# Embedding table and half of the projection weight in one load, scaled by chunks on ScalarE

## What was changed

The host lays the embedding table and the first 256 columns of the projection weight side by side, so that each partition reads one run of 6 KB, and one load of 768 KB brings both; the second half keeps its own load. The multiplication by the norm weight moves from VectorE, where it was one operation, to ScalarE, one operation for each of the four chunks, and TensorE waits for each chunk by itself. The four products of zeros between the ids and the projection are left out.

```diff
--- before.py
+++ after.py
@@ -34,9 +34,9 @@
 WARM_UP = 6
 
 
-def tower_program(nc, ids, embT, cols, rows, projT, wqkvT, woT, gate_up, down_left, down_right, out):
+def tower_program(nc, ids, embT_projT, cols, rows, projT, wqkvT, woT, gate_up, down_left, down_right, out):
     T = out.shape[0]
-    DC = embT.shape[1]
+    DC = projT.shape[1]
     D = DC * P
     TB = T // P
     EXPERTS, HALVES, _, _, _, HALF = gate_up.shape
@@ -57,7 +57,7 @@
     GATE_COLS = DC * 2 * (HALF + EXPERTS)
     WIDE = max(GATE_COLS, CHUNKS * max(OUT_COLS))
     SCALE = float(D) ** -0.5
-    assert embT.shape[2] == P and T % P == 0 and HALF * SPP == CHUNKS * P and D == BANK and T == DC * BANK
+    assert embT_projT.shape[1] == DC * (P + D // 2) and T % P == 0 and HALF * SPP == CHUNKS * P and D == BANK and T == DC * BANK
     assert sum(OUT_COLS) == D and len(PIECES) == DC
 
     NW, BQKV, GW = 0, DC, DC + 3 * DC
@@ -88,8 +88,9 @@
 
 
         wv, wq, wk = (chunks_of(raw[:, i, 0:DC * D]) for i in range(1, RAW))
-        proj_half = [chunks_of(raw[:, 0, n * DC * HW:(n + 1) * DC * HW]) for n in range(2)]
-        embT_sb, embT_w = (chunks_of(raw[:, i, DC * D:DC * D + DC * P]) for i in range(2))
+        EMB = DC * P
+        proj_half = [chunks_of(raw[:, 0, EMB + n * DC * HW:EMB + (n + 1) * DC * HW]) for n in range(2)]
+        embT_sb, embT_w = chunks_of(raw[:, 0, 0:EMB]), chunks_of(raw[:, 1, DC * D:DC * D + EMB])
         wqkv_hi, wqkv_lo = (
             [chunks_of(t[:, :, :].rearrange("p c v -> p (c v)")[:, 0:DC * D]),
              chunks_of(t[:, :, :].rearrange("p c v -> p (c v)")[:, DC * D:2 * DC * D]),
@@ -191,8 +192,8 @@
         assert TB == 16
 
 
-        ids_in, cols_in, rows_in, embT_in = (sem(n) for n in ("ids_in", "cols_in", "rows_in", "embT_in"))
-        proj_in = [sem(f"proj_in{n}") for n in range(2)]
+        ids_in, cols_in, rows_in, embT_proj_in = (sem(n) for n in ("ids_in", "cols_in", "rows_in", "embT_proj_in"))
+        proj_in = sem("proj_in")
         wv_in, wq_in, wk_in, wo_in = (sem(n) for n in ("wv_in", "wq_in", "wk_in", "wo_in"))
         raw_in = [sem(f"raw_in{i}") for i in range(RAW)]
 
@@ -263,9 +264,9 @@
         @block.sync
         def _(sp):
             sp.dma_start(ids_sb[:], ids).then_inc(ids_in, 16)
-            sp.dma_start(embT_sb, embT).then_inc(embT_in, 16)
-            for n in range(2):
-                sp.dma_start(proj_half[n], projT[n]).then_inc(proj_in[n], 16)
+
+            sp.dma_start(raw[:, 0, 0:EMB + DC * HW], embT_projT).then_inc(embT_proj_in, 16)
+            sp.dma_start(proj_half[1], projT).then_inc(proj_in, 16)
             for part, (dst, landed) in enumerate(((wv, wv_in), (wq, wq_in), (wk[:], wk_in))):
                 sp.dma_start(dst, wqkvT[part]).then_inc(landed, 16)
             sp.dma_start(rows_sb[:], rows.to_broadcast([P, rows.shape[1]])).then_inc(rows_in, 16)
@@ -276,7 +277,7 @@
             for u in range(UNITS):
                 if u == 0:
                     sp.wait_ge(projected, 2)
-                    sp.wait_ge(embT_scaled, 1)
+                    sp.wait_ge(embT_scaled, DC)
                     sp.wait_ge(embT_squared, 1)
                 if u in (1, 2):
                     sp.wait_ge(wqkv_hi_done, u * DC)
@@ -366,7 +367,10 @@
                 act.wait_ge(qkv_done, part + 1)
                 act.activation(qkv[:, part], ps_gu[:, part], ACT.Copy, scale=k_x1).then_inc(qkv_ready, 1)
 
-            act.wait_ge(embT_in, 16)
+            act.wait_ge(cols_in, 16)
+            act.wait_ge(embT_proj_in, 16)
+            for c in range(DC):
+                act.activation(embT_w[:, c], embT_sb[:, c], ACT.Copy, scale=cols_sb[:, NW + c:NW + c + 1]).then_inc(embT_scaled, 1)
             act.activation(embT_sq, embT_sb, ACT.Square).then_inc(embT_squared, 1)
             act.wait_ge(consts, 2)
             act.activation(ident_r[:], ident[:], ACT.Copy).then_inc(ident_ready, 1)
@@ -510,11 +514,6 @@
             dve.wait_ge(zeros_ready, 2)
             dve.tensor_scalar(ids_b[0:TB, :], ids_f[:, 1], 0.0, float(P - 1), ALU.max, ALU.min).then_inc(ids_fixed, 1)
 
-            dve.wait_ge(embT_in, 16)
-            dve.wait_ge(cols_in, 16)
-            dve.tensor_tensor(embT_w, embT_sb, cols_sb[:, NW:NW + DC, None].to_broadcast([P, DC, P]),
-                              ALU.mult).then_inc(embT_scaled, 1)
-
             dve.wait_ge(consts, 4)
             for b in range(DC):
                 dve.wait_ge(ids_spread, b + 1)
@@ -527,6 +526,7 @@
             dve.tensor_scalar(absent_wide[:], count[:, 0:1].to_broadcast([P, P]), 0.0, ABSENT / SCALE, ALU.is_equal,
                               ALU.mult).then_inc(absent_widened, 1)
 
+            dve.wait_ge(cols_in, 16)
             dve.tensor_scalar(k_bias, cols_sb[:, BQKV + 2 * DC:BQKV + 3 * DC], SCALE, None, ALU.mult).then_inc(k_bias_ready, 1)
             for n in range(2):
                 dve.wait_ge(projected, n + 1)
@@ -722,13 +722,12 @@
                 if j % 4 == 3:
                     ins.then_inc(ids_spread, 1)
 
-            keep_busy(1, ps_acc)
-            keep_busy(3, ps_acc, HW)
-
-            pe.wait_ge(embT_scaled, 1)
             for n in range(2):
-                pe.wait_ge(proj_in[n], 16)
+                if n == 1:
+                    pe.wait_ge(proj_in, 16)
                 for c in range(DC):
+                    if n == 0:
+                        pe.wait_ge(embT_scaled, c + 1)
                     ins = pe.matmul(ps_h[n], embT_w[:, c], proj_half[n][:, c], start=(c == 0),
                                     stop=(c == DC - 1))
                 ins.then_inc(projected, 1)
@@ -943,13 +942,14 @@
     def column(v):
         return v.reshape(-1, P).T
 
+    proj = chunked(a["L0_tok_proj_weight"].T)
     data = {
         "ids": x.reshape(P, TB).T,
-        "embT": chunked(emb.T),
+        "embT_projT": np.concatenate([chunked(emb.T).reshape(P, -1), proj[:, :, 0:D // 2].reshape(P, -1)], axis=1),
         "cols": np.concatenate([column(a["L0_tok_norm_weight"]), column(bv), column(bq), column(bk),
                                 chunked(a["L0_ffn_gate_w"].T).reshape(P, DC * E)], axis=1),
         "rows": np.concatenate([a["L0_attn_b_out"], a["L0_ffn_gate_b"], a["L0_ffn_expert_bias"]])[None, :],
-        "projT": chunked(a["L0_tok_proj_weight"].T).reshape(P, DC, 2, D // 2).transpose(2, 0, 1, 3),
+        "projT": proj[:, :, D // 2:],
         "wqkvT": np.stack([chunked(w.T) for w in (wv, wq, wk)]),
         "woT": chunked(a["L0_attn_w_out"].T),
```

## The computation

```python
def _L0_tok_ref(input_ids, emb_table, norm_weight, proj_weight):
    hard_emb = emb_table[input_ids - VOCAB_OFFSET]
    hard_emb_norm = rms_norm(hard_emb, norm_weight, EPS)
    proj = jnp.einsum('bsd,ed->bse', hard_emb_norm, proj_weight)
    return rms_norm(proj, None, EPS)
...
h = _L0_tok_ref(x, L0_tok_emb_table, L0_tok_norm_weight, L0_tok_proj_weight)
h = h + _L0_attn_ref(_layernorm(h, axis=-1), L0_attn_w_qkv, L0_attn_b_qkv, L0_attn_w_out, L0_attn_b_out)
h = h + _L0_ffn_ref(_layernorm(h, axis=-1), L0_ffn_gate_w, L0_ffn_gate_b, L0_ffn_expert_bias, L0_ffn_w_gate_up, L0_ffn_w_down)
```

## Where the time went without the edit

| | before |
|---|---|
| median of 3 runs | 146.15 us (145.74 to 146.53) |
| the profiled execution, its own time | 146.16 us |
| its span | 144.6 us |
| TensorE matmul busy | 136.4 us, 94% |
| VectorE busy | 121.6 us, 84% |
| ScalarE busy | 101.8 us, 70% |
| data moved | 44.76 MB, mean 310 GB/s |
| chain that ended last | TensorE 82%, DMA 8%, ScalarE 3% |

### Profiler output for the unedited kernel

The page is one execution under the profiler, slowest core; times in us unless marked ns, Lnnn a source line. Parts: engine busy times, 40 slices in busy tenths (PEclk is TensorE's granted clock), DMA queues, the critical chain, the costliest instruction groups (busy, mean ns, idle before and its releaser), DMA issues.

```text
span 144.6 us, 2532 instructions
## 1 busy us (share of the span) xinstructions
PE 136.4 (94%) x913; PEld 127.1 (88%) x913; DVE 121.6 (84%) x189; ACT 101.8 (70%) x177; POOL 3.4 (2%) x14
## 2 busy tenths in 40 slices
PE   7999899999999999999999999999999999999760
PEld 2775686869999999999999999999999999999650
DVE  2949995988999999999999999999999999722260
ACT  3219926569899888899887789988997788222340
POOL 2000400001000000000000000000000000000000
PEclk9999999999999999999999999999999999999999
DMA  3999999995289898999999899999899950277187
GB/s 98 392 410 377 384 426 432 417 436 237 44 337 381 309 352 318 316 396 380 374 374 327 266 413 371 308 404 402 357 318 330 326 207 0 83 238 252 48 289 256
DMA packets 9067, 44.76 MB, mean 310 GB/s; under 512 B 848, under 2 KB 4960, under 8 KB 5472
## 3 DMA queue, kind: packets, MB, share of 16 engines
q1 hardware_dynamic: 8912, 44.58, 81.3%
q10 hardware_dynamic: 144, 0.02, 0.1%
HBM read 40.41 MB, written 4.19 MB: 309 GB/s over the span
## 4 chain that ended last, share of the span: by engine, by line
PE 82%; DMA 8%; ACT 3%; SPq 2%; issue 1%; DVEq 0%; DVE 0%; ACTq 0%
PE ps_gu L854 40%; PE ps_acc L886 11%; PE ps_x L886 10%; DMA raw<-wqkvT 8%; PE ps_gu L900 3%; PE ps_t L865 3%; PE ps_gu L820 3%; PE ps_gu L757 3%; PE ps_t L900 2%; ACT slot_hi L363 1%; PE ps_acc L775 1%; PE ps_gu L775 1%; PE ps_t L704 1%; PE ps_gu L704 1%; PE ps_t L787 1%
## 5 line engine op out<-in xcount | busy, mean ns | idle before, releaser
L341 ACT ACTIVATE slot_hi<-raw 128x704 fp32r<-128x704 f32 x64 | 46.8, 787 | 0.0
L854 PE MATMUL ps_gu<-slot_hi,x1T_hi 128*128 128x352 f32 x120 | 39.8, 331 | 0.0
L854 PE MATMUL ps_gu<-slot_lo,x1T_hi 128*128 128x352 f32 x120 | 38.9, 324 | 0.0
L854 PE MATMUL ps_gu<-slot_hi,x1T_lo 128*128 128x352 f32 x120 | 38.8, 323 | 0.0
L475 DVE TENSOR_TENSOR slot_lo<-raw,slot_hi 128x1408 fp32r<-128x1408 f32 x24 | 38.1, 1618 | 0.2
L466 DVE TENSOR_TENSOR slot_lo<-raw,slot_hi 128x816 fp32r<-128x816 f32 (+3 forms) x32 | 26.0, 883 | 0.0
L343 ACT ACTIVATE slot_hi<-raw 128x816 fp32r<-128x816 f32 (+3 forms) x32 | 22.7, 782 | 1.8 <-DMA raw<-down_right 1.0
L854 PEld LDWEIGHTS ps_gu<-slot_hi,x1T_hi 128*128 128x128 f32 x120 | 22.6, 188 | 0.1
L854 PEld LDWEIGHTS ps_gu<-slot_hi,x1T_lo 128*128 128x128 f32 x120 | 22.6, 188 | 0.0
L854 PEld LDWEIGHTS ps_gu<-slot_lo,x1T_hi 128*128 128x128 f32 x120 | 22.6, 188 | 0.0
L349 ACT ACTIVATE qkv<-ps_gu,stat 128x352 f32<-128x352 f32 x16 | 8.9, 555 | 7.6 <-PE ps_gu L854 7.6
(11 more groups left out here) (177 smaller groups left out, 222.9 us busy)
## 6 DMA issues: line engine op xcount, KB each, us to landing
raw<-gate_up SPq DMA_DIRECT2D x16, 1408.0 KB, 8.1
raw<-down_left SPq DMA_DIRECT2D x4, 1496.0 KB, 8.9
raw<-down_right SPq DMA_DIRECT2D x4, 1320.0 KB, 8.1
raw<-wqkvT SPq DMA_DIRECT2D x3, 1024.0 KB, 9.8
out<-raw SPq DMA_DIRECT2D x4, 544.0 KB, 3.4
raw<-projT SPq DMA_DIRECT2D x2, 512.0 KB, 4.8
wo<-woT SPq DMA_DIRECT2D x1, 1024.0 KB, 14.4
out<-raw SPq DMA_DIRECT2D x2, 480.0 KB, 3.1
```

Of the source, the lines that this page charges most:

```text
L341: act.activation(gate_part(slot_hi, u)[:, k, :, 0:HALF], gate_raw(u, k), ACT.Copy).then_inc(hi_done, 1)
L854: ins = pe.matmul(ps_gu[:, 2 * (u % 2) + g, 0:HALF], x[:, c], w[:, c, g, 0:HALF], start=(c == 0 and n == 0), stop=(c == DC - 1 and n == 2))
```

## On the chip

Run time went up by 1.9%.

The changed kernel is slower. Its median is 148.75 us (147.09 to 149.27, 6 runs) against 145.70 us (145.52 to 146.53, 6 runs) for the kernel before beside it: a ratio of 1.0189, 95% interval 1.0148 to 1.0229. Five of its six runs took 148.61 us or more, with a mean granted TensorE clock of 0.982 to 0.988, and the sixth took 147.09 us, with a mean clock of 1.000. The profiled execution is one of the five (148.77 us) and has a span of 147.0 us.

The account below looks back on a forecast made before the run. Where the change acts, loads were taken to bound the kernel. Earlier issue (up to 0.46 us) and faster carrying (at most 0.4 us) were counted as 0.4 us: 146.15 - 0.4 = 145.75 us, range 145.1 to 147.1 us.

Parts of the forecast that it names:

- The start of the projection: TensorE's first projection product: joined table lands about 5.4 us, ScalarE pass takes 0.29 us, start near 5.75 us against 5.67 us.
- The products of zeros: On TensorE ahead of the projection: the removed products, 0.72 us of work, held nothing up.
- rival case with 147.6 us: TensorE idles about 0.9 us, its clock falls, projection halves last some 2 us longer; 147.6 us; slower by over 0.5%: 0.18.
- The loads: SyncE's load queue: issues up to 0.46 us earlier, joined load at most 0.4 us faster; 0.4 us counted of 0.86 us.
- the last landing to set the end: wqkvT's last part lands at 15.25 us; the end moves with it if TensorE has finished the projection by then.

## Looking back

### Why the prediction was wrong

The main cause is ScalarE's table load, which the change put on the path that sets the end. The first ScalarE operation of the kernel used to wait for one load, and the profile showed the table load at 1.16 us, ahead of that wait. In the changed kernel the first ScalarE operation waits for two loads, the norm weights and the joined load, and the profile shows the table load at 5.78 us, behind them. Whether the second wait or the other operation moved it was not tried apart. With one tiny ScalarE operation put ahead of the two waits, the table load ran at 1.15 us again and the time went from 148.75 to 146.14 us; with that and the four products of zeros put back it was 145.84 us, against 145.78 us for the kernel before. The late table load cost twice: about 1.3 us by itself, and about 1.6 us through TensorE's clock, which fell while the engine waited for it.

**The start of the projection.** The prediction priced the way from the landing to the first product as one ScalarE pass of 0.29 us, taken from a copy of the same shape, and had the product start at 5.75 us. This is the step that failed. The load landed late by little (the chain had it at 5.71 us, 5.4 us was forecast), but behind it came 1.28 us of table load and 0.41 us for the first chunk (an operation of 0.386 us, not 0.29 us). The first product started at 7.53 us. The table load stood in the profile before, at the start of ScalarE's work; the question to put was what would keep it there. The Trainium skill ("ScalarE: Activation LUTs", section "What ACT_TABLE_LOAD costs") gives about 1283 ns for such a load, and this trace agrees, with 1.28 us at either place.

**The products of zeros.** The prediction said that the four products of zeros that were left out held nothing up, and left a fall of TensorE's clock without them to a rival case with 147.6 us. That they held nothing up was right: before, TensorE waited 0.26 us more behind them for its load. But they were filling time, and what they filled grew: TensorE idled 2.77 us instead of the 0.9 us that the prediction reckoned with, the granted clock fell from 1.00 to 0.50, and the first half took 3.59 us instead of 1.97 us. The mechanism of the rival was right; its cause, the missing products alone, was not. With the table load early and no products of zeros, TensorE idled 0.81 us in the profiled run, the half took 2.00 us, and seven of ten runs were below 146.4 us; the other three took about 147.6 us, without a lower granted clock on record, and why stays open. With the products put back and the table load late, two of four runs were still at 148.7 to 148.9 us. With the whole wait filled by nine products of zeros, the time was 147.15 us: of the loss, 148.75 - 147.15 = 1.6 us was the clock, and the remaining 1.3 us, down to the 145.84 us with the table load early as well, is about the length of the table load.

**The loads.** The prediction counted 0.4 us for earlier landings, out of up to 0.46 us of earlier issue of every later load and up to 0.4 us of faster carrying of the joined one. The joined load was no sooner in than its second part alone had been: it landed at 5.71 us, and before, the first product had started on that part at 5.67 us. The lead of the later issues was lost on the way: SyncE's three issues of the attention weights took 1.86 us instead of 1.41 us, and the last of them left at 3.52 us in both kernels. Why they took longer is not shown. The landings came earlier all the same, by an amount that differs from profile to profile: ScalarE started on the first attention weight at 9.42 us instead of 10.35 us, but at 10.06 us with the table load early, where the last one landed at 15.12 us instead of 15.25 us.

The prediction also took the last landing to set the end as long as TensorE had finished the projection by then. It had, at 12.84 us (9.88 us before), and still the end moved by the projection. What the condition left out is ScalarE's order: it splits the projection's result first and the remaining attention weights behind it, and that splitting began at 15.28 us instead of 12.46 us.

Without the loss a gain of 0.4 us did not show either: with the table load early and the products of zeros in place, the ratio to the kernel before was 0.9999 (0.9981 to 1.0017, so a gain of 0.3 us at the most). In the profile of that kernel the chain of waits has no load on it up to 24 us, since the projection, which now waits for 768 KB and a scaling, started at 6.08 us instead of 5.67 us, and its second half at 7.91 us instead of 7.89 us, behind the first half and no longer behind a load. So the projection can have taken up what the loads gave. It is not shown: that profiled run took 145.70 us and the one of the kernel before 146.16 us, and the runs of the kernel before differ by more than that among themselves (145.29 to 146.66 us).

### What to carry to other kernels

When a change makes another operation the first of ScalarE, or gives the first one a second wait, look where the table load will stand; a tiny operation that waits for nothing late kept it at the start here (1.15 us). Before taking out filler ahead of a dependent stretch on TensorE, work out how long the engine idles after all the other edits: here the granted clock fell to 0.50 behind 2.77 us of it and stayed there for some 3 us. A larger joined load lands later than its first part did (the table at 5.71 us, where VectorE could start on it at 3.85 us before), so what needed only that part must be cheap behind it. And an issue saved on a queue is a gain only if the issues behind it keep the lead: here it was gone three issues later.

### What was not expected of the hardware

The granted clock of the profile is not to be trusted at the start. The kernel before has, in the view of windows (the last column but two is the granted clock):

```profile
0.90:3.60 2.70, 2.69 (x8) 0.99 (x9) 0.76 (x4) 1.28 (x1) 0.68 (x6) 1.00 0.53 131
```

It shows 1.00 from 0.9 to 3.6 us, where six products of 512 columns took 2.74 us, 0.46 us each; nine of the same, put ahead of the projection to fill TensorE's wait, took 2.13 us from 5.14 us on, 0.24 us each. The pace also changes at another place from one execution to the next: the same sixteen small products before the projection took 1.32 us in the changed kernel's profile and 1.91 us in that with the table load early, with a clock of 1.00 in both. The Trainium skill ("TensorE: Matmul & The Clock Gate", Part 1, "The HAM clock gate") says that the product at which the clock changes differs between runs of one kernel; these rows fit that, though they are of two kernels, with one profile each, whose TensorE programs are the same up to there. It may be behind the spread, 147.09 to 149.27 us for the changed kernel and 147.06 to 147.33 us once TensorE's wait ahead of the projection was filled; that is not shown, and a full pace that comes late would not show in the granted clock of such a run.
